# Graph network kernel: four of five edge filters made in the product stage, factors and filter finish kept in PSUM, second bias as a bf16 matmul

## What was changed

Of the 391 filters 309 are now made in the product stage and 82 in the layers (two per layer block). Steps of the filter pipeline are spread one by one over four of every five blocks. The row factor of `run_on` goes to a PSUM bank, a slot for each of the four rows, and `finish` works in place in the filter's bank. The second bias, split in three bf16 parts, comes into the bank by a bf16 matmul ahead of the others, and `biased2` is gone. The filter's PSUM banks go from four to three for each matmul step.

```diff
-ODD0 = 11
-MADE_IN_C = [b for b in range(NB) if b < ODD0 or b % 3 == 1]
-ND = NB - len(MADE_IN_C)
+DNUM, DDEN = 4, 5
+LAG = 3
+slot_of = lambda n: n * DDEN // DNUM
+block_of = lambda f: slot_of(f + LAG) + 2
+ND = sum(1 for f in range(NB) if block_of(f) < NB)
+MADE_IN_D = {block_of(f): f for f in range(ND)}
+MADE_IN_C = [b for b in range(NB) if b not in MADE_IN_D]
...
-            FB = 4
+            FB = 2
...
-            ps1, ps2 = banks[0:Q], banks[Q:2 * Q]
+            ps1, ps2 = banks[0:R], banks[R:2 * R]
+            factors = banks[2 * R][:].rearrange("p (c d) -> p c d", d=D)
+            steps_at = {slot_of(n): n for n in range(ND + LAG)}
...
-                        if b % 3 == 0 and 0 <= 2 * (b // 3) - 8 < ND:
-                            pool.wait_ge(s_z24, 2 * (b // 3) - 7)
+                        if b - U in steps_at and 0 <= steps_at[b - U] - LAG < ND:
+                            pool.wait_ge(s_z24, steps_at[b - U] - LAG + 1)
...
-                    for f in range(Q):
-                        basis_of(f)
-                    for s in range(NB):
-                        q, j = divmod(s, 3)
-                        if j < 2:
-                            soft1(2 * q + j)
-                            basis_of(2 * q + Q + j)
-                        else:
-                            soft2(2 * q - 4)
-                            soft2(2 * q - 3)
+                    basis_of(0)
+                    basis_of(1)
+                    for n in range(ND + LAG):
+                        soft1(n)
+                        basis_of(n + 2)
+                        soft2(n - 2)
...
-                            if f >= Q:
-                                pe.wait_ge(s_g4, f - Q + 1)
-                            z = ps2[f % Q]
-                            for c in range(C4):
-                                for part in (excess, a1):
-                                    last = nc.tensor.matmul(z[:, c * D:(c + 1) * D], part[:, f % Q, c * P:(c + 1) * P],
-                                                            v2_sb[:], start=part is excess, stop=part is a1)
+                            if f >= R:
+                                pe.wait_ge(s_fin, f - R + 1)
+                            z = ps2[f % R]
+                            nc.tensor.matmul(z[:], one_b[:], c2_b[:], start=True, stop=False)
+                            for part in (excess, a1):
+                                for c in range(C4):
+                                    last = nc.tensor.matmul(z[:, c * D:(c + 1) * D], part[:, f % R, c * P:(c + 1) * P],
+                                                            v2_sb[:], start=False, stop=part is a1 and c == C4 - 1)
                             last.then_inc(s_z24, 1)
...
-                    for s in range(NB):
-                        q, j = divmod(s, 3)
-                        if j < 2:
-                            z1(2 * q + 2 + j)
-                        if j:
-                            z2(2 * q - 3 + j)
+                    pe.wait_ge(s_one, 1)
+                    for n in range(ND + LAG):
+                        z1(n + 1)
+                        z2(n - 1)
...
-                                nc.vector.tensor_scalar(factor[:], before, edge_same[:, b, c:c + 1],
+                                nc.vector.tensor_scalar(factors[:, c], before, edge_same[:, b, c:c + 1],
                                                         edge_first[:, b, c:c + 1], ALU.mult, ALU.add).then_inc(s_fac, 1)
                                 dve.wait_ge(s_fac, C4 * b + c + 1)
-                                nc.vector.tensor_tensor(rows_e[:, r, c, :], factor[:], prod_e[:, b % R, c, :], ALU.mult
+                                nc.vector.tensor_tensor(rows_e[:, r, c, :], factors[:, c], prod_e[:, b % R, c, :], ALU.mult
                                                         ).then_inc(s_row if c < C4 - 1 else s_run, 1)
-
-                    def biased2(f):
-                        if 0 <= f < ND:
-                            dve.wait_ge(s_z24, f + 1)
-                            nc.vector.tensor_tensor(ps2[f % Q][:], ps2[f % Q][:], c2_all[:], ALU.add).then_inc(s_zb4, 1)
...
-                            nc.vector.scalar_tensor_tensor(gt[:], ps2[f % Q][:], -LN2, a2[:, f % Q], ALU.add, ALU.max
-                                                           ).then_inc(s_g4, 1)
+                            g = ps2[f % R][:]
+                            nc.vector.scalar_tensor_tensor(g, g, -LN2, a2[:, f % R], ALU.add, ALU.max).then_inc(s_g4, 1)
...
-                            nc.vector.tensor_tensor(efl[:, b % U].rearrange("p c d -> p (c d)"), gt[:], ef4[:, f % Q],
+                            nc.vector.tensor_tensor(efl[:, b % U].rearrange("p c d -> p (c d)"), g, ef4[:, f % Q],
                                                     ALU.mult).then_inc(s_fin, 1)
...
                     for s in range(NB):
-                        q, j = divmod(s, 3)
                         products(s + 1)
                         run_on(s)
-                        if j == 0:
-                            finish(2 * q - 6)
-                            finish(2 * q - 5)
-                        if j == 1:
-                            biased2(2 * q - 4)
-                            biased2(2 * q - 3)
+                        if s in steps_at:
+                            finish(steps_at[s] - LAG)
```

More of the change, by code:

```diff
@@ L1210, in gnn @@
             prod_e = sbt("prod_e", [P, R, C4, D])
-            factor = sbt("factor", [P, D])
+            one_b = sbt("one_b", [96, P], BF16)
+            c2_b = sbt("c2_b", [96, BLK], BF16)
+            c2_hi, c2_mid, c2_lo = (sbt(n, [96, BLK], BF16) for n in ("c2_hi", "c2_mid", "c2_lo"))
+            c2_rest = sbt("c2_rest", [96, BLK])
             rows_e = sbt("rows_e", [P, U, C4, D])
@@ L1214, in gnn @@
             ef4 = sbt("ef4", [P, Q, BLK])
-            gt, excess = sbt("gt4", [P, BLK]), sbt("excess4", [P, Q, BLK])
-            a1, a2 = sbt("a14", [P, Q, BLK]), sbt("a24", [P, Q, BLK])
+            excess, a1, a2 = (sbt(n, [P, R, BLK]) for n in ("excess4", "a14", "a24"))
             fa, fb, fixed = sbt("fa", [P, D]), sbt("fb", [P, D]), sbt("fixed", [P, D])
             fa_t, fb_t, ct = sbt("fa_t", [P, P]), sbt("fb_t", [P, P]), sbt("ct", [P, P + 1])
-            ps1, ps2 = banks[0:Q], banks[Q:2 * Q]
-            s_v, s_fac, s_row, s_run = (sem(n) for n in (
-                "s_edge_products", "s_factor_ready", "s_row_ready", "s_block_run"))
+            ps1, ps2 = banks[0:R], banks[R:2 * R]
+            factors = banks[2 * R][:].rearrange("p (c d) -> p c d", d=D)
+            steps_at = {slot_of(n): n for n in range(ND + LAG)}
+            s_v, s_fac, s_row, s_run, s_link4 = (sem(n) for n in (
+                "s_edge_products", "s_factor_ready", "s_row_ready", "s_block_run", "s_link4"))
             s_sq4, s_bas4, s_z14, s_r1, s_e14, s_l14, s_x14 = (sem(n) for n in (
                 "s_squared4", "s_basis4", "s_z14", "s_r1", "s_e14", "s_l14", "s_excess14"))
-            s_z24, s_zb4, s_r2, s_e24, s_l24, s_g4, s_fin = (sem(n) for n in (
-                "s_z24", "s_z24_biased", "s_r2", "s_e24", "s_l24", "s_g4_ready", "s_filter_in_place"))
+            s_z24, s_one, s_r2, s_e24, s_l24, s_g4, s_fin = (sem(n) for n in (
+                "s_z24", "s_bias_ready", "s_r2", "s_e24", "s_l24", "s_g4_ready", "s_filter_in_place"))
             s_di = [sem(f"s_dist4_in{r}") for r in range(Q)]
@@ L1236, in gnn @@
             run_rows = run_d[0:EP, :].rearrange("(p k) d -> p k d", k=EPP)
-            block_of = lambda f: 3 * (f // 2) + ODD0 + f % 2
-            filter_of_block = {block_of(f): f for f in range(ND)}
             stored_in = lambda r: 16 * len(range(r, NB, U))
@@ L1280, in _ @@
                         load_ef(r)
-                    for r in range(Q, Q + 2):
-                        load_dist(r)
                     for s in range(NB + 2):
-                        q, j = divmod(s, 3)
                         load(s + U)
                         store_run(s - 2)
-                        if j:
[L1288 to L1291, removed]
+                        if s in steps_at:
+                            n = steps_at[s]
+                            load_dist(n + Q)
+                            if n >= Q:
+                                load_ef(n)
                     for r in range(U):
@@ L1327, in soft1 @@
                         if f < ND:
-                            l = a1[:, f % Q]
+                            l = a1[:, f % R]
                             act.wait_ge(s_z14, f + 1)
-                            if f >= Q:
-                                act.wait_ge(s_z24, f - Q + 1)
-                            nc.scalar.activation(excess[:, f % Q], ps1[f % Q][:], ACT.Relu, bias=c1_over[:]
+                            if f >= R:
+                                act.wait_ge(s_z24, f - R + 1)
+                            nc.scalar.activation(excess[:, f % R], ps1[f % R][:], ACT.Relu, bias=c1_over[:]
```

(68 more changed lines are left out.)

## The program it belongs to

```python
bf = jnp.exp(coeff * (dist[:, None] - centers[None, :]) ** 2)
bf = ssp(bf @ W1 + b1)          # ssp(x) = softplus(x) - ln 2
bf = ssp(bf @ W2 + b2)
cut = jnp.where(dist < R_MAX, 0.5 * (jnp.cos(jnp.pi * dist / R_MAX) + 1.0), 0.0)
msg = h[src] * edge_feat * bf * cut[:, None]
agg = jax.ops.segment_prod(msg, dst, num_segments=n_nodes)
out = ssp(agg @ W3 + b3)
```

## Baseline

| | us |
|---|---|
| median of three runs | 5271.7 |
| the profiled execution's own time | 5276.15 |
| its span in the trace | 5274.4 |
| TensorE busy | 3681.2 (70%) |
| VectorE busy | 3327.8 (63%) |
| ScalarE busy | 2638.7 (50%) |
| GpSimd busy | 1945.6 (37%) |

### Its profile

One profiled execution on the slowest core, in us unless ns is written; L12 is line 12 of the kernel. 1 busy time (PEld: TensorE's weight loads), 2 busy tenths in 40 slices (PEclk: granted clock), 3 DMA queues, 4 the chain that ended last, 5 costly groups with the idle time before them and its releaser, 6 DMA issues. The chain is left out here.

```text
span 5274.4 us, 66130 instructions
## 1 busy us (share of the span) xinstructions
PE 3681.2 (70%) x22246; PEld 2362.6 (45%) x22246; DVE 3327.8 (63%) x6093; ACT 2638.7 (50%) x4148; POOL 1945.6 (37%) x1883
## 2 busy tenths in 40 slices
PE   3888886799999999999993545555454545555432
PEld 2777774354555544544441433333333334333322
DVE  6999996445444444430114777777777777777774
ACT  2666664334444443420003666666666666666743
POOL 4222002100010010001115666666666666666653
PEclk9888887899999999999996666666766666666665
DMA  3333334588888888887764555555545555555542
GB/s 105 133 132 132 127 128 155 179 259 256 249 257 253 259 254 254 259 246 219 226 205 134 160 157 168 160 164 163 167 146 172 167 156 161 167 160 161 166 127 54
DMA packets 657506, 949.16 MB, mean 180 GB/s; under 512 B 71859, under 2 KB 425000, under 8 KB 657272
## 3 DMA queue, kind: packets, MB, share of 16 engines
q1 hardware_dynamic: 566567, 811.50, 48.0%
q0 software_dynamic: 59936, 119.71, 9.2%
q10 hardware_dynamic: 30768, 15.26, 1.0%
HBM read 689.18 MB, written 257.01 MB: 179 GB/s over the span
## 5 line engine op out<-in xcount | busy, mean ns | idle before, releaser
L1303 POOL DMA_INDIRECT hgat<-x_rows,edge_src x1564 | 1557.4, 996 | 776.4 <-issue 447.6
L953 PE MATMUL bank<-gran,hp 128*128 128x490 bf16 x7056 | 1521.9, 373 | 51.3 <-DVE hp L1096 38.2
L1386 PE MATMUL bank<-v_sb,excess 128*128 128x128 f32 x2032 | 599.6, 383 | 812.0 <-issue 740.0
L953 PEld LDWEIGHTS bank<-gran,hp 128*128 128x128 bf16 x7056 | 679.3, 96 | 841.2 <-DVE hp L1096 40.2
L1386 PEld LDWEIGHTS bank<-v_sb,excess 128*128 128x128 f32 x2032 | 484.9, 288 | 950.9 <-issue 927.3
L806 POOL DMA_INDIRECT x_sb<-h_rows,last_i x147 | 139.7, 950 | 1706.0 <-DMA h_rows<-h_out 1638.0
L1386 PE MATMUL bank<-v_sb,a 128*128 128x128 f32 x2032 | 575.9, 371 | 253.5 <-issue 253.3
L595 PEld LDWEIGHTS bank<-hi_hot,lo_hot 128*128 128x128 bf16 x7840 | 545.1, 155 | 225.5 <-ACT stage L536 68.4
L595 PE MATMUL bank<-hi_hot,lo_hot 128*128 128x49 bf16 x7840 | 573.3, 219 | 103.3 <-DVE hi_hot L431 101.1
L1430 DVE TENSOR_SCALAR factor<-rows_e,edge_same,edge_first 128x128 f32<-128x128 f32 x1564 | 552.2, 353 | 132.8 <-DVE rows_e L1433 72.6
L536 ACT CAST stage<-bank 128x490 bf16<-128x490 f32 x784 | 451.1, 575 | 305.5 <-PE bank L595 305.5
(11 more groups left out here) (228 smaller groups left out, 4548.2 us busy)
## 6 DMA issues: line engine op xcount, KB each, us to landing
gran<-step_counts SPq DMA_DIRECT2D x336, 857.5 KB
dist<-weight_by_step SPq DMA_DIRECT2D x391, 256.0 KB
running_products<-rows_e SPq DMA_DIRECT2D x391, 256.0 KB
step_counts<-stage SPq DMA_DIRECT2D x112, 857.5 KB
ef<-in_edge_attr SPq DMA_DIRECT2D x391, 224.0 KB
edge_filter_times_attr<-g_out SPq DMA_DIRECT2D x137, 256.0 KB
efl<-edge_filter_times_attr SPq DMA_DIRECT2D x137, 256.0 KB
hgat<-x_rows,edge_src POOLq DMA_INDIRECT x1564
```

Of the source, the lines that this page charges most:

```text
L953: last = nc.tensor.matmul(y, hp[:, 7 * g + i, part, :], gran[:, g, :, i * IS:(i + 1) * IS], start=first, stop=last_)
L1303: pool.indirect_dma_start(out=hgat[:, b % U, c, :], out_offset=None, in_=x1_d, in_offset=bass.IndirectOffsetOnAxis(ap=edge_src[:, b, c:c + ...
L1386: last = nc.tensor.matmul(z[:, c * D:(c + 1) * D], part[:, f % Q, c * P:(c + 1) * P], v2_sb[:], start=part is excess, stop=part is a1)
```

## Expected

The prediction took TensorE to pace the layers and GpSimd, at 5.12 us a block, to be nearest its limit in the product stage. 5271.7 - 117 - 105 gave about 5050, put at 5065 us, between 4960 and 5200 us.

## On the chip

Run time went down by 2.9%.

The changed kernel takes 5117.0 us against 5274.9 us for the kernel before on the same chip, a ratio of 0.9705 (95% interval 0.9688 to 0.9722). The profiled execution spans 5113.3 us, 161.1 less than before.

A forecast was written before the change was run, and what follows sets the result against it.

The forecast's parts named there:

- the two terms of the sum: Whole kernel: about 117 us off the layers and 105 us off the product stage, subtracted from 5271.7 us.
- Layers, forecast 117 us: Convolution layers, paced by TensorE: 55 filters fewer at 2.13 us each take about 117 us off the path.
- Product stage, forecast 105 us less: Product stage, GpSimd nearest its limit at 5.12 us a block: 0.27 us less waiting over 391 blocks, 105 us.
- a third of the 0.8 us of waits per block: Product stage: singly spread steps remove a third of the remaining 0.8 us of waits, 0.27 us a block.
- VectorE, forecast at 4.2 us a block: Product stage: VectorE loses the bias add, gains 55 finishes, some 4.2 us a block, under GpSimd's 5.12.
- the bias's move to TensorE: Product stage: VectorE loses the bias add, TensorE rises to about 3.7 us a block; both stay under GpSimd's 5.12.
- The way to a slower kernel: Product stage: TensorE stalls 3.8 us per filter, 8.3 us each; stage about 2570 us, kernel near 5400; slower, chance 0.10.

## Review

### Why the total was right and the sum behind it was not

The main cause of the gain is that 55 filters left the convolution layers, where TensorE sets the pace. From the first granule of matmuls to the last, the layers went from 1875.6 to 1714.4 us; the first gather of the product stage starts 162.4 us earlier, and the whole span is 161.1 us shorter. With four filters per layer block and two of three filters in the product stage, the rest as changed, the kernel took 5238.1 us, a ratio of 0.9956 instead of 0.9705.

That 5117.0 us came so near to the forecast of 5065 us, and inside its range, is in part luck: of the two terms of the sum one was 44 us too small and the other 104 us too large.

**Layers, forecast 117 us, measured 161: right in kind, too small.** The forecast took 2.13 us of matmuls for each of the 55 filters. TensorE's busy time fell by 110.9 us, as that says. It left out TensorE's idle time, which fell by another 50.3. TensorE had waited 38.2 us for the node features that VectorE splits into bf16 parts, 16.1 for VectorE's softplus and 9.6 for ScalarE's basis; afterwards 9.1 for the first and nothing for the other two. VectorE lost 219 us of work there (715.25 to 496.21). With four filters per layer block back, the rest as changed, TensorE's idle time there was 70.9 us again. An engine at 38% of a stage still held up the one that set it.

**Product stage, forecast 105 us less, measured 1.4: the step that failed.** The prediction said that gathers at 5.12 us a block were nearest to the limit and that steps spread singly would take away a third of the 0.8 us of waits per block; no row stood behind the third. The waits did not shrink. They changed their name, from VectorE's products (137.5 us of GpSimd's waits before, 2.4 after) to a remote event, a semaphore update that the profile ties to no instruction (114.5 before, 351.2 after): 315.5 us in all before and 369.5 after. A gather comes every 1.25 us while GpSimd is free to run, but every 1.48 us over the stage, before as after (2319.5 and 2318.1 us for 1564 gathers). The gathers themselves got cheaper, 958 ns instead of 996, 58 us in all, and the waits took that up. VectorE, forecast at 4.2 us a block, came to 4.50, mostly because its row factor cost 412 ns in PSUM where it had cost 353 in SBUF; that too left the stage as it was.

**What sets the stage goes with the number of gathers, not with the filters.** The stage of 2318.1 us is 1949 us of gathers with their issue time and 369.5 us of waits, and the waits come with pauses: stretches of some 4 us in which all engines start late though their data is ready, 77 in the stage. With two of the four gathers of each block left out the stage took 1855.4 us, with ScalarE 97% busy and one pause. With 446 us of ScalarE's work left out and all gathers in, it took 2297.1. With 52 filters fewer it took 2287.6. So 55 more filters cost next to nothing there, and nothing was to be gained there by evening out the filters. Nor does the duration of a gather show in it: with the row factors back in SBUF the gathers took 26 us more in all, and the stage 2310.9 us.

**With the bias on VectorE the move was not free, in the one order of steps that was tried.** The forecast counted the bias's move to TensorE as a small gain of VectorE time below the limit. With the bias added by VectorE again and 309 filters in the stage, the stage took 2424.6 us, 106.5 more, and the kernel 5231.9 us, a ratio of 0.9943: most of the gain gone. VectorE was not full, 470.75 of 600 us; it stood twice in the chain of every filter, which is the likely reason, though no other order of its steps was run. The factors in PSUM, on the other hand, are worth nothing that can be measured: with them back in SBUF the ratio is 0.9711 against 0.9705.

**The way to a slower kernel did not come about.** It took TensorE's 937.1 us of issue idle ahead of the second matmuls (idle time to which the profile ties no releaser) for stalls that every filter brings along, which would have made the stage 2570 us. After the change the second matmuls' issue idle is 171.6 us, with more filters, and another 583.5 us stands before the first matmul of a filter. With half of the gathers left out, and 309 filters all the same, the second matmuls' issue idle is 3.0 us. So it was waiting that the profile had no releaser for, not a price per filter. TensorE's granted clock in the stage was 0.67 of full speed before (busy 301.18 of 600 us) and 0.76 after (351.99 of 600), a mean of its two levels, 1.2 and 2.4 GHz.

What stays open is what holds the engines in a pause. Taking 9% of the DMA completion writes away (47,257 to 42,937, by one attribute DMA instead of two) left 76 pauses and a ratio of 0.9704; so it is not their number alone. All but one or two pauses vanished when the gathers were halved, and also when the stage ran at one gather in 1.55 us with the bias on VectorE.

The trace has one hint that no run followed up. Its list of semaphore updates is far from complete in this stage (8,596 entries where instructions and completion writes make some 54,700). In the 8 us ahead of a pause of VectorE's row chain in the changed kernel it has at most 15 entries, mostly some 0.7 us apart, which is also the step at which TensorE and VectorE move in a pause; with half of the gathers it has 126 in 8 us on average. The updates themselves may be slow there, or the profiler's recording of them may hold the engines up, so that the pauses are in part an effect of measuring. Slow stretches in the list do not suffice for a pause: they are there with the bias on VectorE too. No run separates the two.

### What to carry to other kernels

When work moves from a stage with one limit to a stage with another, price it in each by that stage's own limit: here it was worth 2.9 us a filter where it left (161 / 55) and nothing where it went. Before you count on waits that go away, look at whether the rate over a whole stage is the same across variants. A rate that stays at 1.46 to 1.48 us a gather, whether ScalarE has 446 us less to do or 52 filters are made elsewhere, points to a limit outside that work, even if single gathers run at 1.25. And look at an engine that a chain crosses twice, even if it is not full: here the second crossing went with 106 us more in the stage.

### What the runs showed of the hardware

In these traces all engines lose several us at once while their data is ready (that the recording itself has a part in it is not ruled out, as said under what stays open). A stretch of the timeline after the change (start, duration, engine, line, idle before):

```profile
3774.12 0.28 PEld L1386 LDWEIGHTS bank<-v_sb,excess 128*128 128x128 f32 x1 [0.23 <-issue]
3774.14 0.41 DVE L1434 TENSOR_SCALAR bank<-rows_e,edge_same,edge_first 128x128 f32<-128x128 f32 x1 [0.99 <-issue]
...
3775.56 0.29 DVE L1437 TENSOR_TENSOR rows_e<-bank,prod_e 128x128 f32<-128x128 f32 x1 [1.01 <-DVE bank L1434]
3775.56 0.29 PEld L1386 LDWEIGHTS bank<-v_sb,excess 128*128 128x128 f32 x1 [1.16 <-issue]
...
3777.03 0.69 ACT L1350 ACTIVATE a<-bank,soft_max 128x512 f32<-128x512 f32 x1 [5.38 <-remote]
3777.07 0.34 SPq L1268 DMA_DIRECT2D dist<-weight_by_step  x1
...
3777.74 0.95 POOL L1306 DMA_INDIRECT hgat<-x_rows,edge_src  x1 [3.86 <-remote]
```

In this stretch TensorE and VectorE step together, one instruction in 0.7 or 1.4 us. ScalarE starts at 3777.03, though the matmuls whose result it reads had ended at 3764.33 (the sixteen of line 1386 that belong to that filter) and its own work before it at 3771.65. Of 309 filters some 80 met such a delay of over 1 us, about 440 us together. Before the change there were 53 pauses of 12.8 us on average, after it 77 of 4.1.

VectorE's row factor, 128x128 f32, costs more with its output in PSUM: 412 ns, and 358 in SBUF. GpSimd's gathers were cheaper beside it, 958 against 975 ns. The Trainium skill, "SBUF — State Buffer", section "SBUF: two separate sides", says that GpSimd can't write its DMA descriptors while VectorE runs an instruction in a mode that takes both ports of the pair that they share. No run shows in which mode the row factor ran; the direction agrees, and at 17 ns a gather the effect did not reach the time.
